# Sharing the first rounding between two engines, one queue for the weights, and another order of the work

## The edit

Four things change, and nothing of what is computed does.

- ScalarE's DMA queue issues only the first piece of the weights and the small table; SyncE's queue issues the other four pieces, between the first and the second x group.
- VectorE rounds the second half of the first x group (256 columns) and the whole first piece; ScalarE keeps the first half of that x group. New semaphores say when VectorE's parts are ready, and the counts for the pieces shift by one.
- VectorE prepares the first router's table (which needs the small table) between the two new roundings.
- The lists of calls of all four engines are put in another order over the whole kernel. TensorE makes the hi products of both first pieces and the first router's product before the lo products.

The start of the diff's parts, with the reordering beyond the start cut off:

```diff
             load_x(0)
-            load_w(1)
-            load_w(3)
+            for c in range(1, MC):
+                load_w(c)
             load_x(1)
...
             def x_high(g):
+                part = HALVES[0] if g == 0 else slice(0, TOKENS)
                 act.wait_ge(x_in[g], 16)
-                a.activation(group(x_hi, g), group(x_raw, g), ACT.Copy).then_inc(x_hi_ready, 1)
+                a.activation(group(x_hi, g)[:, part], group(x_raw, g)[:, part], ACT.Copy).then_inc(x_hi_ready, 1)
...
                 load_w(0)
                 act.dma_start(small_sb[:, :], small).then_inc(small_in, 16)
-                load_w(2)
-                load_w(4)
...
             x_high(0)
-            win_high(0)
             win_high(1)
             win_high(2)
+            win_high(3)
+            win_high(4)
+            own_logits1(0)
             gates(0, 0)
...
+            def win0_high():
+                dve.wait_ge(win_in[0], 16)
+                v.tensor_copy(piece(win_hi, 0), piece(win_raw, 0)).then_inc(win0_hi_ready, 1)
+
+            def x0_half():
+                dve.wait_ge(x_in[0], 16)
+                v.tensor_copy(group(x_hi, 0)[:, HALVES[1]], group(x_raw, 0)[:, HALVES[1]]).then_inc(x0_half_ready, 1)
...
             clear_warm()
+            x0_half()
+            router1_high()
+            win0_high()
+            router1_low()
             x0_low()
+            condition()
             win0_low()
-            router1_high()
-            router1_low()
-            router2_high()
-            times_up(0, 0)
-            condition()
+            turn_logits1(0)
             ranks()
-            turn_logits1(0)
             route(0, 0)
...
             run_idle(10)
             conditions()
             first_hi(0, 0)
+            first_hi(1, 0)
             first_hi(0, 1)
+            route_group(0)
+            first_hi(1, 1)
+            give_condition()
             first_lo(0, 0)
+            first_lo(1, 0)
             first_lo(0, 1)
-            first_hi(1, 0)
-            first_hi(1, 1)
-            route_group(0)
             first_lo(1, 1)
-            first_lo(1, 0)
-            give_condition()
-            up(0, 2)
             gate(0, 2)
             gate(0, 3)
+            up(0, 2)
+            gate(0, 4)
             route_group(1)
-            gate(0, 4)
             up(0, 3)
```

More of the change, by code:

```diff
@@ L148, in build @@
         win_hi_ready, win0_lo_ready, win_lo_ready = sem("win_hi_ready"), sem("win0_lo_ready"), sem("win_lo_ready")
+        win0_hi_ready, x0_half_ready = sem("win0_hi_ready"), sem("x0_half_ready")
         later_hi_ready, later_lo_ready = sem("later_hi_ready"), sem("later_lo_ready")
@@ L225, in win_low @@
             def win_low(c):
-                pool.wait_ge(win_hi_ready, c + 1)
+                pool.wait_ge(win_hi_ready, c)
                 p.tensor_tensor(piece(win_lo, c), piece(win_raw, c), piece(win_hi, c).bitcast(f32),
@@ L278, in _ @@
             win_low(3)
+            win_low(4)
             x_low(1)
-            win_low(4)
             x_low(2)
@@ L283, in _ @@
             spread_weights(0)
+            h_low(0, 0)
             later_low(0)
-            h_low(0, 0)
             h_low(0, 1)
@@ L289, in _ @@
             h_low(0, 4)
+            later_low(1)
             h_low(1, 0)
-            later_low(1)
             spread_weights(1)
-            blocks()
+            spread_weights(2)
             h_low(1, 1)
-            spread_weights(2)
             h_low(1, 2)
@@ L298, in _ @@
             h_low(1, 4)
+            blocks()
             later_low(2)
             h_low(2, 0)
+            spread_weights(3)
             h_low(2, 1)
-            spread_weights(3)
             h_low(2, 2)
@@ L413, in _ @@
             x_high(0)
-            win_high(0)
             win_high(1)
             win_high(2)
+            win_high(3)
+            win_high(4)
+            own_logits1(0)
             gates(0, 0)
-            win_high(3)
             x_high(1)
-            own_logits1(0)
-            win_high(4)
             gates(0, 1)
             x_high(2)
+            exp1(0)
             gates(0, 2)
-            exp1(0)
+            gates(0, 3)
             x_high(3)
-            gates(0, 3)
             gates(0, 4)
+            later_high(0)
+            h_high(0, 0)
+            gates(1, 0)
+            experts()
             own_logits1(1)
-            later_high(0)
-            experts()
-            gates(1, 0)
             own_logits1(2)
             gates(1, 1)
-            h_high(0, 0)
+            h_high(0, 1)
+            h_high(0, 2)
             own_logits1(3)
-            h_high(0, 1)
             gates(1, 2)
-            h_high(0, 2)
             h_high(0, 3)
+            h_high(0, 4)
             gates(1, 3)
+            exp1(1)
+            gates(1, 4)
             later_high(1)
[L443 to L446, removed]
+            y_high(0)
             h_high(1, 0)
             gates(2, 0)
-            y_high(0)
+            own_logits2(0)
             gates(2, 1)
-            own_logits2(0)
             gates(2, 2)
-            b1_high()
+            h_high(1, 1)
             exp2(0)
             gates(2, 3)
-            h_high(1, 1)
+            h_high(1, 2)
+            later_high(2)
             gates(2, 4)
-            h_high(1, 2)
             h_high(1, 3)
+            b1_high()
             gates(3, 0)
@@ L462, in _ @@
             h_high(2, 0)
+            gates(3, 1)
             pen_rows(0)
-            gates(3, 1)
-            relus(0, 0)
             h_high(2, 1)
             y_high(1)
+            relus(0, 0)
             relus(0, 1)
-            h_high(2, 2)
-            gates(3, 2)
             own_logits2(1)
             relus(0, 2)
+            h_high(2, 2)
+            exp2(1)
+            gates(3, 2)
+            relus(0, 3)
             h_high(2, 3)
-            relus(0, 3)
+            gates(3, 3)
             h_high(2, 4)
-            exp2(1)
+            h_high(3, 0)
+            pen_rows(1)
             y_high(2)
-            h_high(3, 0)
             h_high(3, 1)
+            gates(3, 4)
+            relus(1, 0)
             h_high(3, 2)
             own_logits2(2)
[L482 to L486, removed]
             h_high(3, 3)
@@ L490, in _ @@
             relus(1, 2)
+            exp2(2)
             relus(1, 3)
             y_high(3)
+            own_logits2(3)
             pen_rows(2)
-            own_logits2(3)
+            exp2(3)
             relus(2, 0)
-            exp2(3)
             relus(2, 1)
@@ L724, in router2_low @@
                     .then_inc(rt_lo_ready, 1)
+            def win0_high():
[4 more added lines that the diff above has]
+                v.tensor_copy(group(x_hi, 0)[:, HALVES[1]], group(x_raw, 0)[:, HALVES[1]]).then_inc(x0_half_ready, 1)
             def x0_low():
                 dve.wait_ge(x_hi_ready, 1)
+                dve.wait_ge(x0_half_ready, 1)
                 v.tensor_tensor(group(x_lo, 0), group(x_raw, 0), group(x_hi, 0).bitcast(f32),
@@ L731, in win0_low @@
             def win0_low():
-                dve.wait_ge(win_hi_ready, 1)
+                dve.wait_ge(win0_hi_ready, 1)
                 v.tensor_tensor(piece(win_lo, 0), piece(win_raw, 0), piece(win_hi, 0).bitcast(f32),
@@ L753, in _ @@
             clear_warm()
+            x0_half()
+            router1_high()
+            win0_high()
+            router1_low()
             x0_low()
+            condition()
             win0_low()
-            router1_high()
-            router1_low()
-            router2_high()
-            times_up(0, 0)
-            condition()
+            turn_logits1(0)
             ranks()
-            turn_logits1(0)
             route(0, 0)
             route(0, 1)
+            times_up(0, 0)
             route(0, 2)
+            times_up(0, 1)
             route(0, 3)
-            times_up(0, 1)
             route(0, 4)
@@ L771, in _ @@
             route(0, 7)
-            times_up(0, 2)
             route(0, 8)
@@ L775, in _ @@
             route(0, 10)
-            times_up(0, 3)
             route(0, 11)
@@ L782, in _ @@
             route(0, 16)
+            times_up(0, 2)
             route(0, 17)
@@ L785, in _ @@
             route(0, 19)
-            router2_low()
+            router2_high()
             route(0, 20)
             turn_weights(0)
+            times_up(0, 3)
             times_up(0, 4)
@@ L791, in _ @@
             times_up(1, 0)
-            turn_logits1(2)
-            times_up(1, 1)
             times_weight(0, 1)
             times_weight(0, 2)
+            times_up(1, 1)
             times_weight(0, 3)
+            turn_logits1(2)
+            times_weight(0, 4)
             turn_logits1(3)
-            times_up(1, 2)
             route(1, 0)
@@ L802, in _ @@
             route(1, 3)
-            times_weight(0, 4)
             route(1, 4)
+            times_up(1, 2)
             route(1, 5)
-            times_up(1, 3)
             route(1, 6)
             route(1, 7)
```

(173 more changed lines are left out.)

## The computation

```python
logits = (x @ wt.T + repeat(cond @ wg.T)) / 2
scores = softmax(logits); topk_w, topk_idx = top_k(scores, 2)      # normalised
gp = leaky(einsum('th,ehm->etm', x, w_gate)); up = einsum('th,ehm->etm', x, w_up)
y = weighted sum over the chosen experts of (gp * up) @ w_down
y = y + (leaky(x @ sw_gate) * (x @ sw_up)) @ sw_down
prob = softmax(y @ w_router + b_router); mask = top 4 of 16 blocks
h = relu(y @ w1.T + b1)                                            # 512 hidden units, masked by block
out = x + (h * mask) @ w2.T + b2
```

## Baseline

| what | value |
|---|---|
| time, median of 3 runs | 83.68 us (83.67 to 83.98) |
| the profiled execution: its own time | 83.69 us |
| its span in the trace | 81.6 us |
| TensorE busy, share of the span | 77.4 us (95%) |
| VectorE, ScalarE, GpSimd busy | 64.1, 56.8, 43.1 us |
| TensorE's granted clock over the span | 0.999 of full speed |
| chain that ended last, TensorE's share | 88% |
| VectorE's subtraction for the first x group / first piece | 0.69 us / 0.42 us |
| ScalarE's rounding of one x group / one piece | 0.63 us / 0.41 us |
| first x group, first piece, small table: issue to landing | 4.3, 4.6, 4.6 us |

### Profiler output for the unedited kernel

The page is one execution under the profiler, slowest core; times in us unless marked ns, Lnnn a source line. Parts: engine busy times, 40 slices in busy tenths (PEclk is TensorE's granted clock), DMA queues, the critical chain, the costliest instruction groups (busy, mean ns, idle before and its releaser), DMA issues.

```text
span 81.6 us, 1278 instructions
## 1 busy us (share of the span) xinstructions
PE 77.4 (95%) x338; PEld 62.0 (76%) x338; DVE 64.1 (79%) x215; ACT 56.8 (70%) x129; POOL 43.1 (53%) x49
## 2 busy tenths in 40 slices
PE   4999999999999999999999999999999999999960
PEld 4747878878788687888887788888888888888950
DVE  0019498999999889999789968897998929995950
ACT  0656999999988777588799962899945693555600
POOL 7508879079998907699999693692230000000000
PEclk9999999999999999999999999999999999999999
DMA  0799960000000000000000000000003000300303
GB/s 15 169 346 383 404 242 4 0 0 4 0 8 0 4 0 0 0 0 0 0 0 0 0 0 0 8 0 4 0 0 129 0 0 0 129 0 0 137 0 129
DMA packets 2742, 4.31 MB, mean 53 GB/s; under 512 B 432, under 2 KB 1328, under 8 KB 2736
## 3 DMA queue, kind: packets, MB, share of 16 engines
q1 hardware_dynamic: 2160, 3.80, 13.1%
q10 hardware_dynamic: 576, 0.43, 1.7%
HBM read 3.19 MB, written 1.05 MB: 52 GB/s over the span
## 4 chain that ended last, share of the span: by engine, by line
PE 88%; DMA 5%; DVE 1%; ACT 1%; issue 0%
PE bank L931 15%; PE bank L933 15%; PE bank L932 15%; PE bank L1011 6%; PE bank L1017 6%; PE bank L1012 6%; DMA x_raw<-x_t 5%; PE bank L1054 4%; PE bank L1071 3%; PE bank L1065 3%; PE bank L1066 3%; PE bank L961 2%; PE bank L944 1%; PE bank L1082 1%; PE bank L1083 1%; DVE x_raw L647 1%
## 5 line engine op out<-in xcount | busy, mean ns | idle before, releaser
L238 POOL TENSOR_TENSOR h_lo<-h,h_hi 128x512 fp32r<-128x512 f32 x19 | 24.2, 1294 | 7.1 <-ACT h_hi L366 7.0
L357 ACT ACTIVATE act_g<-bank 128x512 f32<-128x512 f32 x20 | 11.9, 597 | 3.9 <-PE bank L933 3.0
L931 PE MATMUL bank<-x_hi,win_hi 128*128 128x512 f32 x36 | 14.4, 401 | 0.1
L933 PE MATMUL bank<-x_lo,win_hi 128*128 128x512 f32 x36 | 14.1, 390 | 0.0
L932 PE MATMUL bank<-x_hi,win_lo 128*128 128x512 f32 x36 | 14.0, 390 | 0.0
L366 ACT ACTIVATE h_hi<-h 128x512 fp32r<-128x512 f32 x20 | 12.1, 627 | 0.8 <-DVE h L628 0.7
L394 ACT ACTIVATE r_hi<-bank 128x512 fp32r<-128x512 f32 x16 | 9.2, 593 | 3.7 <-PE bank L1054 3.6
L620 DVE TENSOR_TENSOR gu<-bank,act_g 128x512 f32<-128x512 f32 x16 | 10.8, 677 | 0.9 <-issue 0.4
L628 DVE TENSOR_TENSOR h<-bank,gu 128x512 f32<-128x512 f32 x16 | 10.6, 683 | 0.7 <-PE bank L1002 0.6
L637 DVE SCALAR_TENSOR_TENSOR r_lo<-bank,r_hi 128x512 fp32r<-128x512 f32 x16 | 10.5, 678 | 0.1
L931 PEld LDWEIGHTS bank<-x_hi,win_hi 128*128 128x128 f32 x36 | 6.8, 188 | 2.6 <-issue 1.2
(11 more groups left out here) (122 smaller groups left out, 159.8 us busy)
## 6 DMA issues: line engine op xcount, KB each, us to landing
x_raw<-x_t SPq DMA_DIRECT2D x4, 256.0 KB, 6.4
out<-x_raw SPq DMA_DIRECT2D x3, 256.0 KB, 2.3
sel_sb<-select SPq DMA_DIRECT2D x1, 576.0 KB, 6.8
w_raw<-w_t SPq DMA_DIRECT2D x2, 256.0 KB, 7.5
win_raw<-w_in ACTq DMA_DIRECT2D x3, 128.0 KB, 4.7
wdn_raw<-w_down SPq DMA_DIRECT2D x1, 320.0 KB, 7.4
win_raw<-w_in SPq DMA_DIRECT2D x2, 128.0 KB, 4.4
out<-x_raw SPq DMA_DIRECT2D x2, 128.0 KB, 1.9
```

Source lines behind the costliest of these rows:

```text
L238: p.tensor_tensor(h_lo[g % 2][:, c, :], h[g % 2][:, c, :], h_hi[g % 2][:, c, :].bitcast(f32), ALU.subtract).then_inc(h_lo_ready, 1)
L357: a.activation(act_g[:, c, :], g_bank(g, c)[:, :], ACT.Prelu, alpha=LEAK).then_inc(gate_ready, 1)
L931: t_.matmul(dst, w_hi, m_hi, start=True, stop=False)
L933: return t_.matmul(dst, w_hi, m_lo, start=False, stop=stop)
```

## Timing with the edit

Slower: a run takes 0.61% more time than it did.

The changed kernel takes 84.17 us (median of 5 runs, 84.03 to 84.33) beside 83.67 us (83.46 to 83.98) for the kernel before: a ratio of 1.0061, 95% interval 1.0040 to 1.0082. It is slower by about 0.50 us. Its profiled execution took 84.33 us with a span of 82.3 us, the slowest of its five, so differences read from this trace come out some 0.2 us larger than those of the medians.

The account below looks back on a forecast made before the run. It took TensorE to bound the kernel almost alone (70.8 of 72.16 us in matmuls). A start between level and 0.3 us worse and 0.2 us gained by the order nearly cancel, giving 83.8 us, range 83.1 to 84.7 us.

Parts of the forecast that it names:

- the order's term: TensorE's whole list: only about 1.3 us are idle steps and two small products, so the new order gains 0.2 us.
- The start, said to be between level and 0.3 us worse: Start: first matmul at 6.25 us, 0.15 us later; first router product at 7.1 to 7.3 us, replacing the slow first pair.
- The rival, that VectorE's copies are held while GpSimd subtracts: Start: GpSimd begins at about 6.0 us; two copies held 0.5 us each give 84.6 us; chance for slower overall 0.36.
- the wait that the sum had for VectorE's own work: Start: after three matmuls, at 6.95 us, TensorE waits for the table's second half and x subtraction (0.69 us), until 7.1 to 7.3 us.

## Review

### Why the prediction was right, and where its sum was not

It forecast 83.8 us, level or a little slower, with a range of 83.1 to 84.7 us; the kernel took 84.17 us, a ratio of 1.0061 (1.0040 to 1.0082). The range held, and so did the side, though the forecast lay only 0.1 us above the kernel before and its chances for level and for slower were nearly the same (0.37 and 0.36). Its two terms, up to 0.3 us lost at the start and 0.2 us gained by the order, add up to 83.5 to 83.8 us; it took the upper end without saying why. Both terms were off by several tenths. That the time came out 0.4 us from the forecast is in part luck: the order's term had the wrong sign, the start's came near through two errors that cancelled, and the range was 1.6 us wide.

**The main cause: the new order loses half a microsecond at the end.** In the changed kernel TensorE needs 17.03 us for its last 82 matmuls, in the kernel before 16.47 us. The five kernels whose traces could be counted there and that had the new order up to the last down product, the changed one among them, needed 16.88 to 17.03 us; the four with the old lists in that part, 16.47 to 16.48 us, whatever their start. With the old loads, roundings and start, and only the new order behind them, the kernel took 84.08 us, ratio 1.0056 (1.0044 to 1.0068): the order alone is enough for the outcome.

The new loads, roundings and start alone, with the old order behind them, took 84.14 us, ratio 1.0066 (1.0054 to 1.0078): they lost 0.32 us in the start stage (up to the first matmul behind the first two pieces and the first router product), 0.31 us more in the middle (from there to the last 82 matmuls; 0.24 us of it stands in one wait, where the kernel before waits 0.06 us and the changed kernel not at all), and nothing at the end (16.48 us). So each half alone is enough, and the two don't add. The order is called the main cause because in the changed kernel itself only 0.18 us of the start's loss is left when its last 82 matmuls begin, against the 0.56 us lost in them, and because the changed kernel was only 0.12 us faster (84.05 us) when GpSimd's first subtraction was made to wait for VectorE's, which took the loss at the start away.

Where the loss is made is narrowed down, not fully settled. Putting back TensorE's order after its last down product made the kernel slower (84.49 us), and putting back the last lists of TensorE, VectorE and ScalarE together brought back 0.15 of 0.56 us (84.09 us); with all three lists put back from about 43 us on, the stretch was 16.47 us again, though a wait of 1.04 us at the joint made that kernel slower as a whole (84.96 us). This points to the order between about 43 and 62 us; it does not prove it, since that wait also let the other engines catch up. The timelines point to group 2. Kernel before, ScalarE and VectorE (rounding of group 2's y, its exponential, the last step of its selection, which is VectorE's choice of four of the sixteen blocks):

```profile
50.48 0.60 ACT L372 ACTIVATE y_hi<-bank 128x512 fp32r<-128x512 f32 x1 [2.33 <-PE bank L1017]
...
57.18 0.26 ACT L376 ACTIVATE e<-d 128x64 f32<-128x64 f32 x1 [0.20 <-DVE d L665]
...
63.18 0.32 DVE L702 STREAM_TRANSPOSE pen_turn<-pen_tok 128x128 f32<-128x128 f32 x1
```

Changed kernel, the same steps, and VectorE's wait for the first of them:

```profile
53.38 0.60 ACT L375 ACTIVATE y_hi<-bank 128x512 fp32r<-128x512 f32 x1 [0.61 <-PE bank L1033]
...
54.01 0.69 DVE L632 TENSOR_TENSOR y_lo<-bank,y_hi 128x512 fp32r<-128x512 f32 x1 [1.73 <-ACT y_hi L375]
...
61.12 0.25 ACT L379 ACTIVATE e<-d 128x64 f32<-128x64 f32 x1
...
65.66 0.31 DVE L702 STREAM_TRANSPOSE pen_turn<-pen_tok 128x128 f32<-128x128 f32 x1
```

The new order does the last down product of group 2 later, behind products of the second block, so its y is rounded 2.9 us later, its exponential comes 3.9 us later and its selection ends 2.5 us later (2.6, 3.6 and 2.2 us in the kernel with the old start and the new order), while VectorE idles for 1.73 us. TensorE has other work at that moment and loses nothing there. Near the end it has to wait for remainders, the `_lo` parts that VectorE makes. At 62.86 us it waits 0.17 us for one of group 1, which VectorE began only at 62.02 us, behind steps of group 2's late selection, though ScalarE had its input ready at 61.23 us:

```profile
60.63 0.60 ACT L397 ACTIVATE r_hi<-bank 128x512 fp32r<-128x512 f32 x1 [0.90 <-PE bank L1070]
...
61.41 0.22 DVE L669 TENSOR_REDUCE z<-e 128x4 f32<-128x64 f32 x1
...
62.02 0.69 DVE L637 SCALAR_TENSOR_TENSOR r_lo<-bank,r_hi 128x512 fp32r<-128x512 f32 x1
...
62.75 0.19 PEld L942 LDWEIGHTS bank<-y_hi,w_hi 128*128 128x128 f32 x1 [0.32 <-DVE r_lo L637]
```

At 64.43 us it waits 0.17 us for group 3's y, since the new list asks for this router product six matmuls after the last down product and not nine; with nine again TensorE waited for group 2 instead (84.49 us). At 70.55 us it waits 0.07 us for group 2's second block; the rest of the 0.56 us lies in steps up to about 0.01 us longer than elsewhere. The nine kernels bear out the link to group 2: the last step of its selection begins 1.4 us after the point with 82 matmuls left in the four that need 16.47 to 16.48 us, and 2.0 or 3.7 us after it in the five that need 16.88 to 17.03 us. That this delay, and not another part of the lists, is what costs the 0.56 us was argued from the traces and not tried by itself.

**The step that failed: "a new order can't gain more than what remains, and I give it 0.2 us".** The prediction saw that TensorE had only about 1.3 us of idle steps, which is right, and took that as a bound on the gain alone. An order can also lose. With the loads, roundings and start of the kernel before, the new order gained nothing in the middle (51.74 against 51.72 us) and lost 0.47 us at the end, and the median rose by 0.46 us. So the term was a loss of nearly half a microsecond in place of a gain of 0.2 us. The changed kernel gets 0.26 us back in the middle, but it enters the middle late, so this is not a gain of the order alone.

**The start, said to be between level and 0.3 us worse: too small, and for another reason.** In the profiled execution it lost 0.44 us. The first matmul came at 6.15 us (6.25 forecast) and the small table at 5.70 us (5.77). The first router product was forecast for 7.1 to 7.3 us and started at 7.49 us, since VectorE's subtraction of the first x group took 1.23 us in place of the 0.69 us that stood in the sum. With GpSimd's first subtraction made to wait for it, it took 0.68 us, the router product started at 6.84 us and the start stage ended 0.65 us earlier, at 9.85 us. In that execution the data had landed about 0.1 us earlier; in another kernel with the same repair, whose first matmul came at 6.14 us, as in the changed kernel, the router product started at 6.95 us and the start stage ended at 9.93 us. So VectorE held by GpSimd cost 0.57 us, and without it the start would have been 0.13 us better than the 10.06 us of the kernel before: the wait that the sum had for VectorE's own work was too long, and the hold that it left out of the sum was larger.

**The rival, that VectorE's copies are held while GpSimd subtracts, named the right pair of engines and the wrong operations.** The casts of the table and the piece took 0.18 and 0.29 us; both began before GpSimd did, at 5.72 and 5.81 us against 6.03 us. What was held were VectorE's subtractions for the first x group and the first piece, by 0.54 and 0.33 us. When the kernel before was given an extra GpSimd subtraction of the first x group, VectorE's two took 0.97 and 0.95 us in place of 0.69 and 0.42 us, and the time rose from 83.62 to 84.34 us. The Trainium skill, "SBUF — State Buffer", section "Who interferes with whom", says that a VectorE instruction with two SBUF inputs contends with a GpSimd instruction that reads SBUF, and that the one that issues first blocks the other; the traces agree (1.23 us behind GpSimd, 0.68 us without it).

**Why the start's loss is not simply added.** Taking the hold away in the changed kernel moved the start stage by 0.65 us in the profiled executions and the median by 0.12 us (84.17 to 84.05 us, with intervals of the ratio that overlap). Of the three kernels that had an early start and the new order, two needed 51.73 and 51.74 us for the middle and one 51.50 us; the changed kernel with its late start needed 51.46 us. So in two of these three the earlier start is in part spent again in the middle, and the last 82 matmuls take nearly as long in all three (16.92 to 17.01 us) as in the changed kernel (17.03 us); which waits take up the gain was not followed further. With both the hold taken away and the last lists put back the kernel took 83.92 us, still above the kernel before (ratio 1.0029, 1.0013 to 1.0045).

### What to carry to other kernels

When one engine is busy 95% of the span, as here, there is little idle time for a new order to win, and it can lose: follow each group's chain through the other engines, and see that its steps don't come later than before, even where the busy engine has other work at that moment, because that work can be missing at the end, as it seems to be here. When work is moved to an engine so that it starts earlier, see what runs beside it there: here GpSimd's first subtraction came 0.39 us earlier and VectorE's for the first x group 0.36 us later, so that their order turned round, and the one subtraction that TensorE waited for took nearly twice as long. And compare two orders at marks of equal work along the chain; the sum at the end hid a loss, a gain and a loss.

### What the runs showed of the hardware

A VectorE operation that is held by GpSimd doesn't show as idle time: it shows as a longer operation. The subtraction of 128x512 from two SBUF tensors took 0.68 to 0.69 us alone and 1.23 to 1.24 us when GpSimd's subtraction had begun 0.09 to 0.10 us earlier. In the kernel before, a cast of only 128x32 took 0.72 us beside GpSimd, and 0.18 us in the changed kernel, where GpSimd had not begun. The other engine can pay too: with VectorE's subtraction of 128x256 begun just before it, GpSimd's first subtraction in the kernel before took 0.96 us in place of 0.74 us.
